# Order within a period of a layer of two attentions and experts: exponentials, a key copy, transpositions and one norm's statistics in other places

### What does this kernel compute?

```python
x = x + xattn(layernorm(x), ctx)      # "a" units: q, k, v, softmax(q k^T) v, Wout
x = x + attn(layernorm(x))            # "b" units: q and k through low-rank factors,
                                      #  scores (B, 20, 64, 64), softmax, v, o_w
x = x + moe(layernorm(x))             # softmax gate, top 6 of 64, gate_up, silu, down,
                                      #  plus the shared expert
# xattn
scores = einsum('bhqd,bhkd->bhqk', qh, kh) * inv_sqrt_d
attn   = softmax(where(causal, scores, min))
out    = einsum('bhqk,bhkd->bhqd', attn, vh) @ Wout.T
# attn
kvd    = rms_norm(k_latent) @ kv_b_w.T          # k_nope and v of 20 heads
scores = einsum('bhqd,bhkd->bhqk', q, k) * scale
ctx    = einsum('bhqk,bhkd->bhqd', softmax(where(causal, scores, min)), v)
```

### Which lines change?

The exponential of a unit becomes a step of its own, X, on ScalarE; for a0, b0 and b1 it follows S as before, for a1 it comes behind the copies of x3T and v2_0, for b2 behind the copy of Ab0x. VectorE copies K3y of tile t directly behind the probabilities Ta1 of tile t+1 (only for the last tile where it was). The transposition x2T goes behind Ab0, Tb2 ahead of q (near the end of the list ahead of the gate products). The statistics of ln1 come behind the copies of Aa0 and Aa1.

```diff
--- before.py
+++ after.py
@@ -75,7 +75,7 @@
 
 
 def score(t, name):
-    return [("S", name, t)]
+    return [("S", name, t), ("X", name, t)]
 
 
 def rest(t, name):
@@ -105,36 +105,40 @@
         o += rest(t + 1, "a0")
     o += both(t, "K0", "K1")
     if nxt:
-        o += score(t + 1, "a1")
+        o += [("S", "a1", t + 1)]
     if t:
         o += job(t - 1, "x3T")
     if nxt:
-        o += job(t + 1, "Ta0") + rest(t + 1, "a1")
-    o += job(t, "v2_0") + score(t, "b0") + both(t, "K2", "K3")
+        o += job(t + 1, "Ta0")
+    o += job(t, "v2_0")
+    if nxt:
+        o += [("X", "a1", t + 1)] + rest(t + 1, "a1")
+    o += score(t, "b0") + both(t, "K2", "K3")
     if nxt:
         o += job(t + 1, "Ta1")
     o += rest(t, "b0")
+    if nxt:
+        o += both(t + 1, "Aa0", "Aa1")
+    o += job(t, "v2_1")
     if pre:
         o += [("stat", "ln1", t + 2)]
-    if nxt:
-        o += both(t + 1, "Aa0", "Aa1")
-    o += job(t, "v2_1") + score(t, "b1")
+    o += score(t, "b1")
     if pre:
         o += [("norm", "ln1", t + 2)]
     if nxt:
         o += job(t + 1, "o") + norm(t + 1, "ln2")
     o += both(t, "K4") + job(t, "Tb0") + rest(t, "b1")
+    o += job(t, "v2_2") + [("S", "b2", t)] + both(t, "Ab0") + [("X", "b2", t)]
     if nxt:
         o += job(t + 1, "x2T")
-    o += job(t, "v2_2") + score(t, "b2") + both(t, "Ab0")
     if pre:
         o += job(t + 2, "xT") + rest(t, "b2") + job(t + 2, "k") + job(t, "Tb1") + job(t + 1, "a") + both(t, "Ab1")
-        o += job(t + 2, "q") + job(t, "Tb2") + job(t + 1, "aT") + both(t, "Ab2")
+        o += job(t, "Tb2") + job(t + 2, "q") + job(t + 1, "aT") + both(t, "Ab2")
     elif nxt:
-        o += job(t, "g00") + rest(t, "b2") + job(t, "Tb1") + job(t + 1, "a") + both(t, "Ab1") + job(t, "g01", "Tb2") + job(t + 1, "aT")
+        o += rest(t, "b2") + job(t, "Tb1") + job(t + 1, "a") + both(t, "Ab1") + job(t, "Tb2", "g00", "g01") + job(t + 1, "aT")
         o += both(t, "Ab2") + job(t, "g02")
     else:
-        o += job(t, "gl0") + rest(t, "b2") + job(t, "Tb1", "u00") + both(t, "Ab1") + job(t, "gt0", "Tb2") + [("exps", 0, t)]
+        o += job(t, "gl0") + rest(t, "b2") + job(t, "Tb1", "u00") + both(t, "Ab1") + job(t, "Tb2", "gt0") + [("exps", 0, t)]
         o += job(t, "u01") + both(t, "Ab2") + job(t, "u02") + [("top", 0, t)]
     o += job(t, "o2") + [("stat", "ln3", t)]
     if pre:
@@ -539,7 +543,7 @@
                 if kind == "stat":
                     act.wait_ge(ln_var[name][0], t + 1)
                     nc.scalar.activation(std[name], mv[name][:, 1:2], ACT.Sqrt, bias=eps5).then_inc(ln_std[name][0], 1)
-                elif kind == "S":
+                elif kind == "X":
                     n, w = NTH["S"][name, t], 2 * SQ * len(pairs_of(name))
                     wait_unit(act, masked_ready, name, t)
                     if n >= 3:
@@ -811,7 +815,10 @@
                     nc.vector.scalar_tensor_tensor(row_of, idx_w[:, 0], -1.0, spare, ALU.add, ALU.add).then_inc(rows_known[0], 1)
 
             for kind, name, t in STEPS:
-                step(kind, name, t)
+                if (kind, name) != ("job", "K3y") or t == NT - 1:
+                    step(kind, name, t)
+                if (kind, name) == ("job", "Ta1") and t:
+                    step("job", "K3y", t - 1)
 
             def expert(i, r):
                 dve.wait_ge(silu_done[0], at(silu_done, i, r + 1))
```

### Where does the old version spend its time?

The page is one execution under the profiler, slowest core; times in us unless marked ns, Lnnn a source line. Parts: engine busy times, 40 slices in busy tenths (PEclk is TensorE's granted clock), DMA queues, the critical chain, the costliest instruction groups (busy, mean ns, idle before and its releaser), DMA issues.

```text
span 815.4 us, 15889 instructions
## 1 busy us (share of the span) xinstructions
PE 784.1 (96%) x6192; PEld 548.5 (67%) x6192; DVE 405.5 (50%) x923; ACT 261.4 (32%) x511; POOL 254.9 (31%) x220
## 2 busy tenths in 40 slices
PE   5999999999999999999999999999999999999996
PEld 4676666776666677564744657877877777877762
DVE  2467584875747577572556752343323232322225
ACT  2337253462725446244320202222222222222210
POOL 2312112121111212010003413555555565555530
PEclk9999999999999999999999999999999999999999
DMA  9760000000000000210002608999999999999958
GB/s 341 296 227 8 14 2 2 14 2 15 2 1 14 1 15 2 88 50 1 14 1 66 232 9 318 357 336 324 328 325 338 327 328 332 316 324 336 306 135 313
DMA packets 47015, 131.66 MB, mean 161 GB/s; under 512 B 8764, under 2 KB 10428, under 8 KB 46960
## 3 DMA queue, kind: packets, MB, share of 16 engines
q1 hardware_dynamic: 32912, 106.16, 34.9%
q0 software_dynamic: 14048, 24.72, 13.3%
HBM read 114.53 MB, written 24.64 MB: 171 GB/s over the span
## 4 chain that ended last, share of the span: by engine, by line
PE 68%; DMA 21%; DVE 4%; issue 3%; ACT 1%; POOL 1%; SPq 0%; POOLq 0%; DVEq 0%; ACTq 0%
DMA sums<-arena 16%; PE job_bank L952 9%; PE s_all L1132 8%; PE job_bank L1052 7%; PE job_bank L987 5%; PE job_bank L1058 4%; PE job_bank L921 4%; PE job_bank L926 4%; DMA arena<-experts_w 3%; PE job_bank L931 3%; PE job_bank L944 3%; PE job_bank L995 3%; PE job_bank L1145 3%; PE s_all L1083 2%; PE s_all L1074 2%
## 5 line engine op out<-in xcount | busy, mean ns | idle before, releaser
L1132 PE MATMUL s_all<-arena 128*128 128x128 f32 x1536 | 182.6, 275 | 3.8 <-DMA arena<-experts_w 2.0
L1132 PEld LDWEIGHTS s_all<-arena 128*128 128x128 f32 x1536 | 176.5, 192 | 5.9 <-issue 3.9
L468 POOL TENSOR_TENSOR arena<-arena,rden 128x512 f32<-128x512 f32 (+1 forms) x40 | 38.3, 957 | 327.2 <-DVE rden L694 327.2
L506 POOL DMA_INDIRECT sums<-arena x62 | 98.3, 1586 | 117.1 <-DVE arena L839 63.2
L497 POOL DMA_INDIRECT arena<-x3n_rows,arena x64 | 67.2, 1050 | 41.6 <-issue 35.7
L618 ACT ACTIVATE arena<-s_all 64x384 f32<-64x384 f32 x64 | 31.0, 484 | 142.3 <-PE s_all L1132 142.3
L608 ACT COPY arena<-job_bank 128x512 f32<-128x512 f32 x64 | 37.4, 586 | 122.3 <-PE job_bank L1118 122.1
L537 ACT COPY arena<-job_bank 128x512 f32<-128x512 f32 (+3 forms) x106 | 55.4, 530 | 62.1 <-PE job_bank L921 21.0
L839 DVE TENSOR_SCALAR arena<-job_bank,arena 128x512 f32<-128x512 f32 x64 | 45.1, 746 | 54.7 <-PE job_bank L1148 36.5
L952 PE MATMUL job_bank<-arena 128*128 128x512 f32 x160 | 70.6, 596 | 0.0
L1052 PEld LDWEIGHTS job_bank<-arena 128*128 128x128 f32 x480 | 56.0, 192 | 10.5 <-issue 10.1
(11 more groups left out here) (133 smaller groups left out, 1115.9 us busy)
## 6 DMA issues: line engine op xcount, KB each, us to landing
arena<-experts_w SPq DMA_DIRECT2D x64, 640.0 KB, 10.9
arena<-experts_w SPq DMA_DIRECT2D x64, 512.0 KB, 8.0
arena<-mw SPq DMA_DIRECT2D x5, 960.0 KB, 14.7
arena<-woT SPq DMA_DIRECT2D x1, 2560.0 KB, 11.2
sums<-arena SPq DMA_DIRECT2D x8, 256.0 KB, 10.5
x3n_rows<-arena SPq DMA_DIRECT2D x8, 256.0 KB, 2.0
sums<-x_all SPq DMA_DIRECT2D x2, 1024.0 KB, 9.6
x_all<-sums SPq DMA_DIRECT2D x8, 256.0 KB, 5.7
```

Source lines behind the costliest of these rows:

```text
L468: nc.gpsimd.tensor_tensor(p, p, rden[:, n % 3, 0:heads].unsqueeze(2).to_broadcast([P, heads, SQ]), ALU.mult).then_inc(norm_done[0], 1)
L506: nc.gpsimd.indirect_dma_start(sums[e % 2], bass.IndirectOffsetOnAxis(row_of[:, e:e + 1], 0), eo[:, e % G], None, bounds_check=TOK - 1, oo ...
L1132: last = mm(gu_bank[r % 2][:, m * P:(m + 1) * P], w[:, k, m], gxT[:, r % 2, k * P:(k + 1) * P], start=k == 0, stop=k == KD - 1)
```

### How long did it take before?

| | before |
|---|---|
| time, median of 3 runs | 818.09 us |
| the profiled execution: its own time, its span | 817.29 us, 815.4 us |
| TensorE matmuls busy | 784.1 us, 96% |
| VectorE, ScalarE, GpSimd busy | 405.5, 261.4, 254.9 us |
| granted TensorE clock | 0.999 |
| from 80 to 140 us: TensorE matmuls busy | 58.84 of 60 us |
| from 480 to 815 us (experts): TensorE matmuls busy, DMA share | 322.22 of 335 us, 0.95 |
| a copy of L646 on VectorE, of L537 on ScalarE, mean | 593 ns, 530 ns |
| an exponential of L547, mean | 588 ns |

### What was expected?

TensorE was taken as the bound, so added stops count in full: +4.2 key copy, +1.8 exponential and x2T, +1 seventh period, less gains of 1.2 and 1.5; net about +4, shaded to +3, gave 821 us, range 815 to 826.

### Faster or slower?

The kernel now needs 0.94% more time.

The changed kernel takes 826.31 us (median of 6 runs, 824.39 to 826.92) against 818.29 us of the kernel before, run beside it (6 runs, 816.18 to 820.16): the ratio is 1.0094, 95% interval 1.008 to 1.0108. It is 8.0 us slower. The profiled execution spans 825.1 us against 815.4.

The account below looks back on a forecast made before the run.

Parts of the forecast that it names:

- What bounds the stage: Attention tile period: TensorE is the bound, its longest series of stops 4.4 us; added stops reach the end in full.
- The key copy behind the probabilities: VectorE copies K3y behind Ta1: Ta1 gets no earlier, Aa1 waits about 1.1 us instead of 0.49; seven times, +4.2.
- The exponential of b2 behind the copy of Ab0x, and x2T behind Ab0: ScalarE: table load of 1.28 follows Ab0x's copy, x2T's copy comes last, product a starts later; +0.3 six times, +1.8.
- The seventh period: Last Aa1 to first expert product: less work stands before product a there; +1.
- The gains: TensorE stops: 1.2 at last values go with Tb2 before q; statistic, early x3T copy, gate products may give 1.5.
- the 4.4 us of stops at value products: TensorE's value products waiting for a VectorE copy: about 3.2 at seven Aa1 stops, 1.2 at the last values.
- The shading: Whole sum: net about +4 shaded to +3, since later vanishing stops may make up part of the delay.

### Why was the prediction right about the two main stops and too low in its size?

The prediction gave 821 us, 815 to 826, with 0.40 for slower by over 0.5% and 0.43 for within 0.5%. Measured were 826.31 us, 8.0 slower, at the upper end of the range (the ratio of 1.0094, on the 818.09 us that it started from, gives 825.8), and the outcome is the one that it held a little less likely than "within 0.5%". Two stops that it named made most of it.

- **What bounds the stage.** It said that TensorE hardly stops and that new stops reach the end in full. So it was: the first expert product came at 502.68 us instead of 494.75, 7.9 us later, of which 1.3 had arisen in the load phase. (It spoke of a period of 39 us; a period is 48.)
- **The key copy behind the probabilities.** It said that the transposed probabilities end just when VectorE takes them, so that moving the key copy K3y behind them wins nothing and holds back Aa1, the value products that reuse the key's PSUM bank: +0.6 seven times, +4.2. The mechanism was right. In the period of the timelines VectorE's copies ended 1.20 us behind the transpositions instead of 0.72, so the stop rose from about 0.49 to 0.91, and not to 1.1. With the swap alone in the kernel before it took 821.0 us against 818.1, +2.9. With the swap alone undone the changed kernel took 824.0 instead of 826.3. The term was too large by about a third.
- **The exponential of b2 behind the copy of Ab0x, and x2T behind Ab0.** It said that the table load of 1.28 us comes out of the shadow and makes the copy of x2T, the input of the product a, late: +0.3 in six periods. The chain on ScalarE came as drawn (Ab0x, load, exponential, copy), but a started 0.50 later behind Aa1 on average, and its stop, 0.16 to 0.26 before, became 0.84 to 0.93. Here the step that failed is the price: it took the stop of a at the copy of x2T for the whole cost, where ScalarE as a whole is late for what follows. With x2T alone put back the stop at a went, but the period stayed at 48.78: the late exponential, through ScalarE's later squares and VectorE's work on a, held up Ab2, the value products of the last unit, by 0.69 to 0.89. With the exponential alone put back a stop of 0.40 to 0.45 came at the transposition Tb1, and the period was 48.54. With both put back, and the key copy and a gate product too, these stops were gone and the period was 47.80; from the kernel with all of that but the exponential (819.0 us, 48.34 a period) to this one (816.2 us), the exponential alone made 0.54 us a period, as much as the pair (0.55: 48.35 with the key copy alone put back, less 47.80).
- **The seventh period.** It gave +1 for the tile with less work ahead of a. It was 2.4: a stop of 1.61 at a and one of 0.46 ahead of Tb1. With x2T back 1.7 of that went, with the gate product g00 back ahead of Tb1 the rest.
- **The gains.** It read 1.2 us of the 4.4 us of stops at value products as those of the last unit, Ab2. That reading failed: of the ten stops behind the 4.4 us two, of 0.78 each, belong to the first steps of the list, five to Aa1 (2.4 us; the other two stops at Aa1, 0.9 us, stand in another row, without a releaser), and only three, of 0.17, to Ab2. For the 1.5 us that it added for the statistic, the x3T copy and the gate products it had named no row. That the total was not far off is thus luck: Tb2 ahead of q, the statistics of ln1 and the exponential of a1, left alone in the kernel, win 0.35 us a period, 2.1 in six, where 2.7 were forecast; which of the three wins it was not separated.
- **The shading.** It took 1 us off in the hope that delay is made up later. The marks in the timelines show nothing made up: each of the six periods added its 0.64 us on average, and the seventh 2.4.

The sum by the traces: key copy +3.1 (0.4 and 6 x 0.45), the exponential of b2, with or without x2T behind it, 6 x 0.54 = +3.2, the seventh period +2.4, gains -2.1; together +6.6 of the 8.0 measured. The main cause of the slowdown is thus two moves in the periods: the key copy K3y put behind the probabilities on VectorE (+3.1), and the exponential of b2 put behind the copy of Ab0x on ScalarE, where its table load, free before, is waited for (+3.2). The later place of x2T adds nothing to the six periods once the exponential is late (48.79 against 48.78 us), but 1.7 of the 2.4 us of the seventh. With the exponential put back x2T's place is not free either: 48.54 less the key copy's 0.45 is 0.3 above 47.80, an estimate that no run tested by itself. The errors of the forecast went both ways: the key copy was 1.1 us too dear, the pair and the seventh period 1.4 each too cheap.

The other 1.4 us are not settled. In the profiles the first q product, in the load phase where nothing was moved, took 5.4 to 5.5 us in the changed kernel and in those with K3y or x2T alone back, but 3.81 in the others, and the experts' stage differs by up to 2.0 us between profiles. Each kernel has one profile only, so it is open whether this belongs to the kernels or to single executions. The medians show such a rest too: with x2T and the gate product put back beside the key copy the median fell by 5.0 us (824.0 to 819.0), where the periods and the seventh period account for 2.4.

In these traces a table load runs directly behind the instruction ahead of the activation that needs it, and does not wait for that activation's input. In the kernel before it ran from 218.95, right behind a copy, while the exponential had to wait for VectorE until 220.76, and cost nothing:

```profile
217.96 0.97 ACT L537 COPY arena<-job_bank 128x512 f32<-128x512 f32 x2 [0.87 <-PE job_bank L915]
...
218.95 1.28 ACT L547 ACT_TABLE_LOAD   x1
...
220.76 0.42 ACT L547 ACTIVATE arena<-arena 128x256 f32<-128x256 f32 x1 [0.53 <-DVE arena L689]
```

Behind the copy of Ab0x, in the changed kernel, it ran from 223.72 to 225.00; the exponential's input was ready at 224.14, and the exponential started at 225.02, 0.88 later. The Trainium skill, "ScalarE: Activation LUTs", section "What ACT_TABLE_LOAD costs", gives about 1283 ns for the load, which the rows bear out (1.28), and about 1380 ns for a drain besides; here the load began 0.01 us behind the copy and the exponential 1.30 us after the load began, so no drain shows.

### What carries over to other kernels?

Before a copy is moved back in an engine's queue, look for the next job that reuses its PSUM bank, not only for the reader of what it writes: with five banks K3y's was taken again five jobs on, by Aa1, and one copy moved cost 2.9 us (821.0 against 818.1). Before a function is moved on ScalarE, see where its table load runs now; a load that hides in the wait for data comes out when ready work is put ahead of it, which cost 0.54 us a period here. And when undoing one move only shifts the stop to the next product, undo the moves on the same engine together before judging either; the length of the period (48.79, then 48.54 or 48.78, then 47.80 us) tells what the list of stops hides.

### What was not expected of the hardware?

In the profiles of the kernels with K3y alone back and with the exponential of b2 alone back, the granted clock of TensorE fell in the seventh period. This is the first of them, in stretches: time, then busy time of PE, PEld, DVE, ACT and POOL, the granted clock, DMA share, GB/s. TensorE had stood for 0.46 and 1.61 us shortly before, and the 2.82 us of the product a became 4.51: 0.55 is nearly the lower level of 1.2 GHz. In the other profile the clock was 0.64 from 370 to 372 us and 0.67 from 372 to 375, and a took 4.51 as well. The changed kernel had the same two stops in its profile, and no such fall.

```profile
366.00:370.00 4.00, 2.31 (x54) 1.62 (x49) 3.37 (x9) 2.79 (x6) 1.04 (x1) 1.00 0.04 10
370.00:372.00 2.00, 1.62 (x4) 1.01 (x5) 0.83 (x3) 1.72 (x3) 0.61 (x1) 0.82 0.01 4
372.00:375.00 3.00, 3.00 (x15) 1.19 (x17) 0.00 (x0) 0.07 (x1) 0.00 (x0) 0.55 0.00 0
375.00:380.00 5.00, 5.00 (x44) 2.56 (x41) 2.99 (x12) 3.59 (x10) 0.00 (x0) 1.00 0.00 0
```
